# Self-attention scores of a decoder layer in 32-by-32 array tiles that stream only the band's columns

## The edit

Each self tile is cut into four blocks of 32 rows, with a column tile of the array each. A block of 32 queries (M) computes 96 keys at most, a block of 32 keys (E) 96 queries at most; at the sequence's ends it is 32 or 64. The window of an M tile is 96 columns per head, laid out by block, that of an E tile stays 128; both are now the moving operand, against a 32-column identity. `take_max` reduces 4 x 96 columns in place of 4 x 128. The layernorm's subtraction and scaling become one operation per sequence with a pointer operand; its epsilon moves to GpSimd, and the subtraction goes ahead of the wait for the root. The loads of the cross weights and columns move from ScalarE's queue to the sync queue behind x. The orders of all engines are new, and the self units come ahead of all cross units. `keep_warm` is defined and not called.

```diff
+BLOCK, BAND = 32, WIN + 32
...
-        ident_groups = sb("ident_groups", [P, 4, R, 32], BF16)
-        ones = sb("ones", [P, P], BF16)
+        ident_groups = sb("ident_groups", [BLOCK, R, BLOCK], BF16)
+        ones = sb("ones", [P, BANK], BF16)
...
-        window = [sb(f"window{n}", [P, P], BF16) for n in range(2)]
-        window_rows = [sb(f"window_rows{n}", [P, 4, P], BF16) for n in range(2)]
+        window = [sb("window0", [BLOCK, 4, T], BF16), sb("window1", [BLOCK, 3, BAND], BF16)]
+        window_rows = [sb("window_rows0", [P, 4, T], BF16), sb("window_rows1", [P, 3, BAND], BF16)]
...
-        UNITS = [(SELF, 0), (SELF, 1), (SELF, 2), (CROSS, 0), (SELF, 3), (CROSS, 1), (CROSS, 2), (CROSS, 3)]
+        UNITS = [(SELF, 0), (SELF, 1), (SELF, 2), (SELF, 3), (CROSS, 0), (CROSS, 1), (CROSS, 2), (CROSS, 3)]
...
-            def add_window(dst, which, r, c):
-                g = slice(32 * r, 32 * r + 32)
-                nc.tensor.matmul(dst[:, :].rearrange("p (i k) -> p i k", i=I)[:, :, 32 * c:32 * c + 32],
-                                 window_rows[which][g, c, :],
-                                 ident_rows[g, :].unsqueeze(1).to_broadcast([32, I, 32]),
-                                 start=(c == 0), stop=False, skip_group_check=True, tile_position=(32 * r, 0))
+            def query_block(a):
+                return slice(BLOCK * a, BLOCK * a + BLOCK), max(0, BAND - BLOCK - BLOCK * a), BAND
+
+            def key_block(a):
+                return slice(BLOCK * a, BLOCK * a + BLOCK), BLOCK * a, min(T, BLOCK * a + BAND)
 
 
             def max_step(s, p, b, r, n, step):
                 if step == 0:
                     dst = take(("max",) + key, n)
                     if s == SELF:
-                        if new(windows_ready, 2):
-                            pe.wait_ge(windows_ready, 2)
+                        if new(windows_ready[1], 1):
+                            pe.wait_ge(windows_ready[1], 1)
                         if new(ident_rows_made, 1):
                             pe.wait_ge(ident_rows_made, 1)
+                        for a in range(4):
+                            rows, _, _ = query_block(a)
+                            nc.tensor.matmul(dst[rows, 0:I * BAND].rearrange("p (i k) -> p i k", i=I),
+                                             ident_rows[g, :],
+                                             window_rows[1][g, min(a, 2), :].unsqueeze(1).to_broadcast([32, I, BAND]),
+                                             start=True, stop=False, skip_group_check=True,
+                                             tile_position=(32 * r, BLOCK * a))
                     else:
                         if new(mask_rows_in, 64):
                             pe.wait_ge(mask_rows_in, 64)
                         if new(ones_made, 1):
                             pe.wait_ge(ones_made, 1)
                         c = TC * (PAIR * p + b)
-                        nc.tensor.matmul(dst[:, 0:I * TC], ones[32 * r:32 * r + 3, :],
+                        nc.tensor.matmul(dst[:, 0:I * TC], ones[32 * r:32 * r + 3, 0:P],
                                          mask_rows[32 * r:32 * r + 3, c:c + TC].unsqueeze(1).to_broadcast([3, I, TC]),
                                          start=True, stop=False, skip_group_check=True, tile_position=(32 * r, 0))
                 dst = bank_of[("max",) + key]
-                if s == SELF and step < 4:
-                    add_window(dst, 1, r, step)
-                if step == 4:
+                if step == 1:
                     if s == SELF:
                         if new(k_split[p], 1):
                             pe.wait_ge(k_split[p], 1)
-                        q, k = kq[p][g, 1, T * b:T * b + T], kq_heads[p][g, :, 0, T * b:T * b + T]
+                        for a in range(4):
+                            rows, lo, hi = query_block(a)
+                            k = T * b + BLOCK * (a - 2)
+                            last = nc.tensor.matmul(dst[rows, 0:I * BAND].rearrange("p (i k) -> p i k", i=I)[:, :, lo:hi],
+                                                    kq[p][g, 1, T * b + BLOCK * a:T * b + BLOCK * a + BLOCK],
+                                                    kq_heads[p][g, :, 0, k + lo:k + hi],
+                                                    start=False, stop=True, skip_group_check=True,
+                                                    tile_position=(32 * r, BLOCK * a))
                     else:
                         if new(cq_ready, p + 1):
                             pe.wait_ge(cq_ready, p + 1)
                         if new(ck_split, p + 1):
                             pe.wait_ge(ck_split, p + 1)
-                        q, k = kq[p][g, 1, T * b:T * b + T], ck_heads[p][g, :, TC * b:TC * b + TC]
-                    nc.tensor.matmul(dst[:, 0:I * KEYS[s]], q, k, start=False, stop=True, skip_group_check=True,
-                                     tile_position=(32 * r, 0)).then_inc(max_made, 1)
+                        last = nc.tensor.matmul(dst[:, 0:I * TC], kq[p][g, 1, T * b:T * b + T],
+                                                ck_heads[p][g, :, TC * b:TC * b + TC], start=False, stop=True,
+                                                skip_group_check=True, tile_position=(32 * r, 0))
+                    last.then_inc(max_made, 1)
                     max_no[key] = len(max_no) + 1
                     taken[n] = ((max_taken, max_no[key]),)
 
                 key = (s, p, b, r)
                 g = slice(32 * r, 32 * r + 32)
                 if step == 0:
-                    take(("exp",) + key, n)
+                    dst = take(("exp",) + key, n)
                     if s == SELF:
-                        if new(windows_ready, 2):
-                            pe.wait_ge(windows_ready, 2)
+                        if new(windows_ready[0], 1):
+                            pe.wait_ge(windows_ready[0], 1)
                         if new(ident_rows_made, 1):
                             pe.wait_ge(ident_rows_made, 1)
+                        for a in range(4):
+                            rows, _, _ = key_block(a)
+                            nc.tensor.matmul(dst[rows, :].rearrange("p (i t) -> p i t", i=I), ident_rows[g, :],
+                                             window_rows[0][g, a, :].unsqueeze(1).to_broadcast([32, I, T]),
+                                             start=True, stop=False, skip_group_check=True,
+                                             tile_position=(32 * r, BLOCK * a))
                 dst = bank_of[("exp",) + key]
-                if s == SELF and step < 4:
-                    add_window(dst, 0, r, step)
-                if step == 4:
+                if step == 1:
                     if s == SELF:
                         if new(q_split[p], 1):
                             pe.wait_ge(q_split[p], 1)
-                        k = kq[p][g, 0, T * b:T * b + T]
+                        for a in (3, 2, 1, 0):
+                            rows, lo, hi = key_block(a)
+                            nc.tensor.matmul(dst[rows, :].rearrange("p (i t) -> p i t", i=I)[:, :, lo:hi],
+                                             kq[p][g, 0, T * b + BLOCK * a:T * b + BLOCK * a + BLOCK],
+                                             kq_heads[p][g, :, 1, T * b + lo:T * b + hi],
+                                             start=False, stop=False, skip_group_check=True,
+                                             tile_position=(32 * r, BLOCK * a))
                     else:
                         if new(ck_ready, p + 1):
                             pe.wait_ge(ck_ready, p + 1)
                         if new(cq_split, p + 1):
                             pe.wait_ge(cq_split, p + 1)
-                        k = ck[p][g, TC * b:TC * b + TC]
-                    nc.tensor.matmul(dst[0:KEYS[s], :], k, kq_heads[p][g, :, 1, T * b:T * b + T],
-                                     start=(s == CROSS), stop=False, skip_group_check=True,
-                                     tile_position=(32 * r, 0))
-                if step == 5:
+                        nc.tensor.matmul(dst[0:TC, :], ck[p][g, TC * b:TC * b + TC],
+                                         kq_heads[p][g, :, 1, T * b:T * b + T], start=True, stop=False,
+                                         skip_group_check=True, tile_position=(32 * r, 0))
+                if step == 2:
                     u = unit_no[s, p]
                     if new(shift_ready, u + 1):
                         pe.wait_ge(shift_ready, u + 1)
                     if new(pair_sel_made, 1):
                         pe.wait_ge(pair_sel_made, 1)
-                    nc.tensor.matmul(dst[0:KEYS[s], :], pair_sel[g, b, 0:KEYS[s]],
-                                     shift[g, u].rearrange("p i t -> p (i t)"), start=False, stop=True,
-                                     skip_group_check=True, tile_position=(32 * r, 0)).then_inc(exp_made, 1)
+                    if s == SELF:
```

(253 more changed lines are left out.)

530 lines of the change are left out of this document (218 added, 312 removed).

## What the kernel has to compute

```
x = x + L0_attn(layernorm(x))      # 16 heads of 8, a query sees itself and the 63 keys before it
x = x + L0_xattn(layernorm(x), ctx, mask)    # 16 heads of 8, 77 keys
x = x + L0_ffn(layernorm(x))       # gate * square(relu(...)), mixed with the token before
# x: 64 sequences x 128 tokens x 128, float32; softmax with its row maximum subtracted
```

## The kernel as it stood

| | before |
|---|---|
| time, median of 3 runs | 130.11 us (129.28 to 130.2) |
| the profiled execution's own time | 130.38 us |
| its span on the slowest core (core 7) | 128.3 us |
| TensorE matmul / weight load busy | 109.9 us (86%) / 68.5 us (53%) |
| VectorE, ScalarE, GpSimd busy | 85.9, 61.6, 43.3 us |
| chain that ended last | PE 65%, DVE 17%, issue 8%, DMA 5% |
| core 4: span, granted clock | 123.5 us, 1.000 |
| the other seven: span, granted clock | 124.3 to 128.3 us, 0.968 to 0.986 |

### Profiler output for the unedited kernel

How to read it: one execution, slowest core, us unless ns; L and a number is a source line. 1 busy time by engine, 2 the same in 40 slices (tenths; PEclk the granted TensorE clock), 3 DMA queues, 4 the chain that set the end, 5 groups by cost and what they waited for, 6 DMA issues and landing times.

```text
span 128.3 us, 4034 instructions; the slowest of 8 cores (123.5 to 128.3 us)
## 1 busy us (share of the span) xinstructions
PE 109.9 (86%) x1386; PEld 68.5 (53%) x1386; DVE 85.9 (67%) x242; ACT 61.6 (48%) x126; POOL 43.3 (34%) x103
## 2 busy tenths in 40 slices
PE   0306997979999999999999999899987999988990
PEld 0204854455456556655467655644653555767880
DVE  4849679897049999984127555783778483588652
ACT  0171412116452364139696775419633969634330
POOL 6769028790000930500005239620249001221100
PEclk9999999985599999999999999999999999999999
DMA  2793000000000000000000000000000000000022
GB/s 72 157 198 81 4 5 8 0 0 0 5 3 0 5 0 8 0 0 5 0 5 0 5 0 5 0 3 3 5 0 0 5 0 0 5 0 3 0 82 82
DMA packets 5374, 2.41 MB, mean 19 GB/s; under 512 B 1144, under 2 KB 5356, under 8 KB 5356
## 3 DMA queue, kind: packets, MB, share of 16 engines
q1 hardware_dynamic: 3916, 1.84, 5.7%
q10 hardware_dynamic: 1440, 0.33, 1.4%
HBM read 1.65 MB, written 0.53 MB: 17 GB/s over the span
## 4 chain that ended last, share of the span: by engine, by line
PE 65%; DVE 17%; issue 8%; DMA 5%; ACT 1%; SPq 1%; DVEq 1%; POOL 1%; ACTq 0%; POOLq 0%
PE bank L392 13%; PE bank L344 13%; DVE neg_max L1243 8%; PE bank L314 7%; PE bank L198 5%; DMA x<-x 5%; PE bank L275 3%; PE bank L221 3%; PE bank L426 3%; PE bank L353 3%; PE bank L406 2%; PE bank L297 2%; PE bank L233 2%; PE bank L268 2%; PE bank L234 1%
## 5 line engine op out<-in xcount | busy, mean ns | idle before, releaser
L1243 DVE TENSOR_REDUCE neg_max<-bank 128x4 f32<-128x512 f32 (+1 forms) x64 | 32.9, 576 | 11.1 <-PE bank L314 11.0
L909 ACT ACTIVATE probs<-bank,mask_cols 77x512 f32<-77x512 f32 x32 | 19.7, 687 | 6.8 <-PE bank L353 6.8
L904 ACT ACTIVATE probs<-bank 128x512 f32<-128x512 f32 x32 | 16.9, 604 | 11.6 <-PE bank L353 11.4
L392 PE MATMUL bank<-probs,v_heads 128*32 128x128 f32 (+1 forms) x512 | 20.0, 282 | 0.0
L773 POOL TENSOR_TENSOR root<-spreads,neg_half 128x2 f32<-128x2 f32 x12 | 8.7, 722 | 28.0 <-DVE spreads L1196 28.0
L746 POOL TENSOR_SCALAR kq_heads<-kq,head_mask 128x256 f32<-128x256 f32 x24 | 11.0, 478 | 19.0 <-ACT kq L837 19.0
L392 PEld LDWEIGHTS bank<-probs,v_heads 128*32 128x32 f32 (+1 forms) x512 | 12.6, 111 | 8.8 <-issue 8.3
L344 PE MATMUL bank<-kq_heads,kq 32*128 32x512 f32 x64 | 14.6, 717 | 0.0
L275 PE MATMUL bank<-ident_rows,window_rows 32*128 32x128 bf16 x256 | 10.9, 226 | 1.3 <-ACT ck L861 0.6
L275 PEld LDWEIGHTS bank<-ident_rows,window_rows 32*128 32x128 bf16 x256 | 7.1, 97 | 8.4 <-issue 7.7
L756 POOL TENSOR_SCALAR ck_heads<-ck,head_mask 128x154 f32<-128x154 f32 x16 | 6.0, 398 | 15.1 <-ACT ck L861 15.1
(11 more groups left out here) (113 smaller groups left out, 183.7 us busy)
## 6 DMA issues: line engine op xcount, KB each, us to landing
x<-x SPq DMA_DIRECT2D x4, 128.0 KB, 6.3
y<-x SPq DMA_DIRECT2D x4, 128.0 KB, 1.9
ctx<-ctx SPq DMA_DIRECT2D x4, 77.0 KB
w_raw<-L_attn_Wq ACTq DMA_DIRECT2D x1, 64.0 KB, 2.7
w_raw<-L_xattn_Wq ACTq DMA_DIRECT2D x1, 64.0 KB, 3.2
wT<-L_attn_Wk SPq DMA_DIRECT2D x1, 64.0 KB, 3.1
w_raw<-L_xattn_Wk ACTq DMA_DIRECT2D x1, 64.0 KB, 3.7
wT<-L_attn_Wv SPq DMA_DIRECT2D x1, 64.0 KB, 6.1
```

Of the source, the lines that this page charges most:

```text
L392: last = nc.tensor.matmul(dst[32 * c:32 * c + 32, T * (2 * b + half):T * (2 * b + half) + T], v_heads[s][p % 2][0:KEYS[s], b, I * r + i, : ...
L904: nc.scalar.activation(dst[:, b, r, :], src[:, :], ACT.Exp).then_inc(exp_done, 1)
L909: nc.scalar.activation(dst[0:TC, b, r, :], src[0:TC, :], ACT.Exp, bias=mask_cols[:, c:c + 1])\
L1243: nc.vector.tensor_reduce(neg_max[:, unit_no[s, p], r, b, :], bank_of["max", s, p, b, r][:, 0:I * KEYS[s]].rearrange("p (i k) -> p i k", i=I),
```

## Timing with the edit

The kernel now needs 6.4% less time.

| | before | after |
|---|---|---|
| time, median | 130.16 us (129.28 to 130.4) | 121.71 us (121.52 to 122.77) |
| ratio, 95% interval | | 0.9362 [0.9294, 0.943] |
| profiled execution, spans of the cores | 130.38 us, 123.5 to 128.3 us | 121.52 us, 118.4 to 119.8 us |
| granted clock by core | 0.968 to 1.000 | 0.993 to 1.000 |

The change is 8.45 us faster. The lines of the page after, taken on core 0: the span, busy time, the granted clock in 40 slices, and the engines' shares of the chain that ended last.

What follows compares the result with a forecast made beforehand. The prediction took TensorE as the limit from 30 to 100 us and VectorE from 20 to 30. It summed 130.1 - 3.5 - 1.0 - 0.5 = 125.1 us and predicted 125.0, range 120.5 to 129.5.

Steps and rivals of the forecast that it cites:

- The scores give 3.5 us: Self score groups on TensorE: four overlapping column tiles save at most 4.9 us, counted as 3.5 because instructions double.
- The reductions give 1.0 us: VectorE's maximum reductions: 384 columns cost some 550 ns, against 681 for 512; eight ahead of the first shift give 1.0 us.
- The clock drop I leave as it is: Clock drop, which one core was spared: left unchanged with no gain counted, since its stretch still waits for reductions.
- Earlier x and earlier subtraction give 0.5 us: Earlier mean subtraction, and x ahead of the cross weights in the queues: together 0.5 us.
- The way to slower, a limit by count: Small matmuls limited by count, 36 ns each: about 10 us added over sixteen groups, 139 us; slower by over 1% 0.10.

## Review

### Why the prediction was right in its direction and wrong in its main term

The forecast was 125.0 us within 120.5 to 129.5, and the measured time is 121.71 us. The direction and the range held; the sum did not. Its largest term was priced too high and the largest cause was not in it, so that the time still fell into the range is partly luck.

**Main cause.** The new orders of the engines. With orders, loads and norms of the change and the old row tiles the kernel took 123.71 us against 129.58 before, 5.9 us less; the array tiles took off another 2.0. Put in the other way round, the tiles alone in the old orders took 126.60 us, 3.0 less, and all the rest another 4.9. Either way the steps add up to 7.9 us; the 8.45 us of the change are to other runs of the kernel before. With only the loads put back the changed kernel took 121.33 us and with only the norms put back 121.43, so neither of these is it.

The gain of the orders has two parts, read from traces and single cores. Before, the clock fell to half near 30 us on most cores; between the same two pieces of work this costs 2.3 to 2.6 us, by comparison with the one profiled core whose clock stayed full. In the new orders with row tiles that fall doesn't come (0.992 to 1.000 on all cores). Among cores at full clock the median span still falls by 3.1 us, from 123.9 to 120.8. In the new orders TensorE has projections and more maximum groups to do while VectorE reduces: from 20 to 30 us it is busy for 10.00 of 10 us, against 8.46 before. That this work in the wait is what shortens the span fits these rows; no single move was tried by itself.

**"The scores give 3.5 us."** This step failed in its price. The forecast took a group of four tiles in proportion to the longest column count, 0.3 us less a group, and subtracted a share for the doubled number of instructions. That column tiles overlap was rightly seen, but a maximum group of four takes 1.23 us in 32-by-32 tiles and 1.28 in row tiles, an exponent group 1.45 and 1.49: about 0.05 us. With half of the columns (192 in place of 384) the score part takes 0.60 us in place of 0.92, so a column costs 1.7 ns and 0.28 us of it don't depend on columns; of the 0.91 us in row tiles 512 columns at that price are, as an estimate, 0.85. In a group of four the fixed part eats what the shorter stream saves.

The tiles gain where the forecast did not look: 16 of the 64 self tiles run in calls of two, where two row tiles take 0.91 to 0.97 us for their scores, as long as four, and two cut ones 0.64 to 0.66. Over all, TensorE's busy time is 102.7 to 103.9 us by core in the change and 104.8 to 105.9 with row tiles, about 2 us more.

The Trainium skill's page "TensorE: Matmul & The Clock Gate" (Measured speedup vs the span model) puts each further tile at about 4 ns; by it, as an estimate, the sixteen tiles of a maximum group would take 0.64 + 15 x 0.004 = 0.70 us, with 0.64 us for 384 columns at the measured 1.7 ns, and the trace has 0.92.

**"The reductions give 1.0 us."** The unit price was right (550 ns forecast, 548 measured). What it is worth isn't separated. With row tiles and 4 x 128 columns the output-bias matmuls start at 34.04 us, in the change at 31.03. Of these 3.0 us 1.1 are there by a projection at 25.09 and 24.00 us, up to which the chain from 20 us on runs through TensorE alone; the rest comes where the chain with row tiles goes through five reductions (3.08 us) and that of the change through none. By 57 us 1.2 us of the lead is left, and the whole of the tiles, scores and reductions together, is worth 123.71 - 121.71 = 2.0 us in the end, where the forecast had 4.5. Neither share was tried by itself.

**"The clock drop I leave as it is."** Wrong: it is gone, and it cost 2.3 to 2.6 us. The forecast read that its stretch waits for reductions, and not that the new order gives TensorE other work in that wait.

**"Earlier x and earlier subtraction give 0.5 us."** x lands 3.7 us after its issue in place of 6.3, but with the old loads it lands after 5.9 and the time is 121.33 us: nothing of it reaches the end. The subtraction's earlier place belongs to the orders and wasn't tried alone.

**The way to slower, a limit by count.** The forecast feared 36 ns for every matmul of a group; a group of four shows no such price (32 score matmuls in 0.92 us, 0.60 with half of the columns). The count shows in another way: TensorE has gaps that come once in about 125 matmuls and their weight loads, behind fetches on the instruction queue. With half of the score columns the groups got shorter and the kernel did not (122.39 us; 118.3 and 118.4 us on its two cores at full clock, against 118.7), the gaps growing from 0.32 to 0.97 and from 0.17 to 1.11 us. That the gaps are waits for instructions is read from this trace; no run changed the fetches.

What stays open: which single move in the orders matters most, and what makes the clock fall. The array tiles in the old orders also kept it up around 30 us (126.60 us in all, 122.2 on cores at full clock). Before, the core whose clock stayed full was idle too, busy for 9.00 of 10 us from 20 to 30 us; and with the exponent tiles alone back in row tiles the clock fell near 40 us with TensorE busy all the time.

### What to carry to other kernels

When matmuls are cut into more and smaller ones, price the group by a measured small-tile group, with its fixed part and its instruction count, and not by columns alone; look also for calls with few tiles, where the cut gained most here. Look at what TensorE does while another engine is the limit: work moved into that wait shortened this kernel, and the stretch at half clock behind it went too. Compare spans among cores at the same granted clock before splitting a gain among causes, and measure what the clock costs between the same two pieces of work, since spans of cores differ for other reasons too.

### What the runs showed of the hardware that was not expected

- Instruction supply. The number of 16 KB fetches on the instruction queue follows the count of matmuls and weight loads: 11 fetches for 1386 of each (before), 13 for 1572 (exponent tiles alone back in row tiles), 15 for 1860 (the change). In the dense stretches of small matmuls, with half of the score columns, the next burst of matmuls starts 2.4 to 2.8 us after a fetch, and TensorE has run dry before that (fetch between 49.25 and 49.50 us, gap from 51.14 to 52.25). The Trainium skill's page "Advanced Engine Details and Errata" (ISA Cache) gives lines of 16 KB with 256 instructions; the trace agrees, with 121 to 126 matmuls and as many weight loads between gaps.
- Two tile shapes that alternate in one group do not overlap. Two row tiles of 32 by 128 and two sets of four 32-by-32 tiles ran in sequence: 1.05, 0.78 and 1.05 us for the first three at full clock on one core, 1.89, 1.43, 2.00 and 1.43 us nearly all at half clock on another, where the whole group took 8.5 us (38.93 to 47.41). The same four score tiles take 0.91 us when all are row tiles. The kernel with only the exponent tiles put back took 127.60 us, longer than with both kinds in row tiles (123.71) or both cut (121.71). The Trainium skill's page "TensorEngine Tiling (Array Packing)" (Key Properties) says that changing the tiling mode drains TensorE; the trace agrees in that the four ran in sequence.
